# Attention's denominators brought together by transfers and VectorE instead of a matmul, and three other moves in the order

## The diff under test

The matmul with the selector `den_sel` goes. In its place GpSimd's queue copies the 32-row blocks of `den_sb` swapped in pairs into a new buffer `den_sw`, and VectorE adds the two; the reciprocals follow at kt 9 to 15 instead of 3 to 9, with the product, the high part and the low part later by as much or more. The quantising moves from kt 17 to 29 to kt 1 to 5 and 19 to 23, the first load of `wt` ahead of the last stores of stage one. After the last unit VectorE handles z tiles 0 and 1 first and the last denominators then, and SyncE no longer waits for them.

```diff
...
@@ -274,7 +272,7 @@
 
 
     QUANT_AT = {}
-    for j, kt0 in enumerate((17, 25)):
+    for j, kt0 in enumerate((1, 19)):
         for part in range(3):
             QUANT_AT[kt0 + 2 * part] = (j, part)
 
...
@@ -393,6 +391,8 @@
             e.dma_start(out=xob[t % 2][:], in_=x_all[t * 128:(t + 1) * 128, :]).then_inc(d_xo[t % 2], 16)
 
         load_pair(0)
+        e.wait_ge(s_gam, 64)
+        e.dma_start(out=wt[:], in_=ffn_src(0)[0]).then_inc(d_q2ld, 16)
         store_group(len(GROUPS) - 2)
         store_group(len(GROUPS) - 1)
         for p in range(HH // 2):
...
@@ -407,12 +407,10 @@
                 i, cols = quant_piece(n)
                 src, w, dst = ffn_src(i)
                 if cols.start == 0:
-                    if i == 0:
-                        e.wait_ge(s_gam, 64)
-                    else:
+                    if i >= 1:
                         e.wait_ge(v_q2, 2 * n)
                         e.wait_ge(d_q2st, 16 * i)
-                    e.dma_start(out=wt[:, 0:w], in_=src).then_inc(d_q2ld, 16)
+                        e.dma_start(out=wt[:, 0:w], in_=src).then_inc(d_q2ld, 16)
                 if cols.stop == w:
                     e.wait_ge(v_q2, 2 * (n + 1))
                     e.dma_start(out=dst, in_=wqt[:, 0:w]).then_inc(d_q2st, 16)
...
@@ -425,9 +423,6 @@
                 e.dma_start(out=a8(dst), in_=r3(srcx[c])).then_inc(d_cx[c % 2], 16)
 
         e.wait_ge(t_av, NT)
-        e.wait_ge(t_tail, NU)
-        e.wait_ge(v_at, NU)
-        e.wait_ge(s_at, NU)
         load_cxn(0)
         e.wait_ge(d_q2st, 16 * 40)
         e.dma_start(out=a8(wq1r), in_=wq1s).then_inc(d_w1, 16)
...
@@ -555,7 +550,7 @@
         def denominators(T):
             u, kt = divmod(T, 32)
             if kt == 0 and u >= 2:
-                e.wait_ge(v_rden, 4 * (u - 1))
+                e.wait_ge(s_den, u - 1)
             for half in range(2):
                 for j, aa in enumerate((a_hi(T, half), alo[T % 6][:, half * 512:(half + 1) * 512])):
                     r0 = 64 * half + 32 * j
...
@@ -563,16 +558,10 @@
                                   tile_position=(0, r0))
             mm.then_inc(t_av, 1)
 
-        def den_rows(u):
-            e.wait_ge(s_den, u + 1)
-            e.matmul(ps_den[u % 2], den_sel, den_sb[:], start=True, stop=True).then_inc(t_tail, 1)
-
         for T in range(0, NT + 2, 2):
             if T < NT:
                 scores(T)
                 scores(T + 1)
-            if T >= 34 and (T - 2) % 32 == 0:
-                den_rows((T - 2) // 32 - 1)
             if T >= 2:
                 values(T - 2)
                 values(T - 1)
...
@@ -584,8 +573,6 @@
         e.wait_ge(v_at, NU - 1)
         e.wait_ge(d_wo, 32)
         for t in range(NZ):
-            if t == 1:
-                den_rows(NU - 1)
             if t == 12:
                 e.wait_ge(v_at, NU)
             if t >= 2:
...
@@ -775,16 +762,21 @@
                 e.scalar_tensor_tensor(out=wqt[:, half], in0=wt[:, half], scalar=rc[:, 0:1], in1=wqt[:, half],
                                        op0=ALU.is_gt, op1=ALU.subtract, saturate=False).then_inc(v_q2, 1)
 
+        def den_sum(u):
+
+            e.wait_ge(d_sw, 64 * (u + 1))
+            e.tensor_add(out=den_sw[:], in0=den_sb[:], in1=den_sw[:]).then_inc(v_sum, 1)
+
         def rden_piece(u, j):
             if j == 0:
-                e.wait_ge(t_tail, u + 1)
+                e.wait_ge(v_sum, u + 1)
             cols = slice(128 * j, 128 * j + 128)
-            e.reciprocal(out=den_sb[:, cols], in_=ps_den[u % 2][:, cols]).then_inc(v_rden, 1)
+            e.reciprocal(out=den_sw[:, cols], in_=den_sw[:, cols]).then_inc(v_rden, 1)
 
         def product(u):
             e.wait_ge(v_rden, 4 * (u + 1))
             e.wait_ge(s_av, u + 1)
-            e.tensor_mul(out=av_sb[:], in0=av_sb[:], in1=den_sb[:]).then_inc(v_prod, 1)
+            e.tensor_mul(out=av_sb[:], in0=av_sb[:], in1=den_sw[:]).then_inc(v_prod, 1)
 
         def attn_low(u):
             p, qc = divmod(u, 4)
...
@@ -799,19 +791,17 @@
             e.scalar_tensor_tensor(out=alo[T % 6][:], in0=a32[T % 6][:], scalar=1.0 / HALF_UP,
                                    in1=a32[T % 6][:].bitcast(BF16)[:, 1:2048:2],
                                    op0=ALU.mult, op1=ALU.subtract).then_inc(v_alo, 1)
-            if u >= 1 and kt in (3, 5, 7, 9):
-                rden_piece(u - 1, (kt - 3) // 2)
-            if u >= 1 and kt == 11:
+            if u >= 1 and kt == 7:
+                den_sum(u - 1)
+            if u >= 1 and kt in (9, 11, 13, 15):
+                rden_piece(u - 1, (kt - 9) // 2)
+            if u >= 1 and kt == 17:
                 product(u - 1)
-            if u >= 1 and kt == 15:
+            if u >= 1 and kt == 25:
                 attn_low(u - 1)
             if kt in QUANT_AT:
                 j, part = QUANT_AT[kt]
                 quantise(2 * u + j, part)
-        for j in range(4):
-            rden_piece(NU - 1, j)
-        product(NU - 1)
-        attn_low(NU - 1)
 
 
         for t in range(NZ):
...
@@ -825,6 +815,13 @@
             for nh in range(2):
                 o = slice(nh * 512, (nh + 1) * 512)
                 e.tensor_add(out=zb[b][:, o], in0=xob[b][:, o], in1=zreg[b][:, o]).then_inc(v_z, 1)
+            if t == 1:
+
+                den_sum(NU - 1)
+                for j in range(4):
+                    rden_piece(NU - 1, j)
+                product(NU - 1)
+                attn_low(NU - 1)
 
 
         for c in range(OC):
...
@@ -942,7 +939,6 @@
         def evacuate(u):
             e.wait_ge(t_av, 32 * (u + 1))
             if u >= 1:
-                e.wait_ge(t_tail, u)
                 e.wait_ge(v_prod, u)
                 e.wait_ge(v_at, u)
             e.activation(out=den_sb[:], in_=ps_den[u % 2], func=AF.Copy).then_inc(s_den, 1)
...
@@ -967,7 +963,7 @@
                 evacuate(u - 1)
             if u >= 1 and kt == 3:
                 evacuate_av(u - 1)
-            if u >= 1 and kt == 13:
+            if u >= 1 and kt == 19:
                 attn_high(u - 1)
         evacuate(NU - 1)
         evacuate_av(NU - 1)
...
@@ -1010,6 +1006,12 @@
                 load_x(XT_AT[s] + 2)
             if s + 6 in GAM_AT:
                 load_gam(GAM_AT[s + 6])
+
+
+        for u in range(NU):
+            e.wait_ge(s_den, u + 1)
+            for r in (0, 32, 64, 96):
+                e.dma_start(out=den_sw[r:r + 32, :], in_=den_sb[r ^ 32:(r ^ 32) + 32, :]).then_inc(d_sw, 16)
 
     with nc.Block() as block:
         @block.sync
...
```

More of the change, by code:

```diff
@@ L34 @@
 HALF_UP = 1.0 + 0.0026
-C_ONE, C_EPS, C_EXPB, C_SEL, C_ID, C_ONES, C_N = 0, 1, 2, 4, 132, 260, 388
+C_ONE, C_EPS, C_EXPB, C_ID, C_ONES, C_N = 0, 1, 2, 4, 132, 260
 def _host_consts():
@@ L45, in _host_consts @@
     c[:, C_EXPB] = -SHIFT + math.log(HALF_UP)
-    for half in range(2):
-        c[64 * half, C_SEL + 64 * half: C_SEL + 64 * half + 64] = 1.0
-        c[64 * half + 32, C_SEL + 64 * half: C_SEL + 64 * half + 64] = 1.0
     c[:, C_ID:C_ID + 128] = np.eye(128, dtype=np.float32)
@@ L83, in build_nc @@
     R0_SZ = 65536
-    R1_SZ = 122880
+    R1_SZ = 124928
     R0B = SBTOP - R0_SZ
@@ L157, in build_nc @@
     den_sb = rb.take("den_sb", [128, 512], F32)
+    den_sw = rb.take("den_sw", [128, 512], F32)
     rc_ = Arena(R1B, R0B)
@@ L190, in build_nc @@
     d_kqv = [sem(f"d_kqv{i}") for i in range(2)]
+    d_sw = sem("d_sw")
     d_q2ld, d_q2st = sem("d_q2ld"), sem("d_q2st")
@@ L198, in build_nc @@
     t_xt, t_mm, t_tr = sem("t_xt"), sem("t_mm"), sem("t_tr")
-    t_gam, t_s, t_av, t_tail = sem("t_gam"), sem("t_s"), sem("t_av"), sem("t_tail")
+    t_gam, t_s, t_av = sem("t_gam"), sem("t_s"), sem("t_av")
     t_h, t_z, t_y = sem("t_h"), sem("t_z"), sem("t_y")
@@ L205, in build_nc @@
     v_gsum, v_gr = sem("v_gsum"), sem("v_gr")
-    v_qa, v_q2, v_alo, v_rden, v_prod, v_at = [sem(n) for n in (
-        "v_qa", "v_q2", "v_alo", "v_rden", "v_prod", "v_at")]
+    v_qa, v_q2, v_alo, v_sum, v_rden, v_prod, v_at = [sem(n) for n in (
+        "v_qa", "v_q2", "v_alo", "v_sum", "v_rden", "v_prod", "v_at")]
     v_hl, v_xb2, v_z, v_out = sem("v_hl"), sem("v_xb2"), sem("v_z"), sem("v_out")
@@ L216, in build_nc @@
     exp_bias = consts[:, C_EXPB:C_EXPB + 1]
-    den_sel = consts[:, C_SEL:C_SEL + 128]
     ident = consts[:, C_ID:C_ID + 128]
```

## The computation

```python
xn = _layernorm(x)                      # x: 4 x 4096 x 1024, float32
q, k, v = split(xn @ w_qkv)             # 16 heads of 64; q and k are scaled to norm 1
attn = softmax(q @ k.T * scale)         # per head, 4096 keys
a = (attn @ v) @ w_out + b_out
Wq = clip(round(W / (mean|W| + 1e-5)), -1, 1)      # for W1 and for W2
f = relu(xn @ Wq1.T + b1) @ Wq2.T + b2
out = x + a + f
```

## Where the time went without the edit

| | |
|---|---|
| median of three runs | 3793.9 us (3791.15 to 4008.27) |
| the profiled execution: time, span of its slowest core | 3805.75 us, 3803.9 us |
| TensorE, VectorE, ScalarE busy | 99%, 56%, 42% of the span |
| chain that ended last | 97% TensorE, 1% VectorE, 1% DMA |
| granted TensorE clock, mean, by core | 0.989 to 0.997 |
| TensorE in unit 8, last score pair's start to first value pair's, where no selector matmul stands between | 1417.01 to 1417.32 |
| TensorE's waits for the low parts `alo`, 1420 to 3040 us | 0.9 us in all |
| VectorE's wait for the last denominators, end of attention | 13.5 us |
| VectorE, one low part, one quantising piece | 1219 ns, 745 to 747 ns |
| the six loads of the next pair in unit 8, first issue | 1412.17 |
| landing of `wt`'s load in the last unit that begins with large loads | 15.9 us after issue |

### Its profile

How to read it: one execution, slowest core, us unless ns; L and a number is a source line. 1 busy time by engine, 2 the same in 40 slices (tenths; PEclk the granted TensorE clock), 3 DMA queues, 4 the chain that set the end, 5 groups by cost and what they waited for, 6 DMA issues and landing times.

```text
span 3803.9 us, 65768 instructions; the slowest of 8 cores (3780.2 to 3803.9 us)
## 1 busy us (share of the span) xinstructions
PE 3754.0 (99%) x25800; PEld 1597.7 (42%) x25800; DVE 2116.8 (56%) x2605; ACT 1599.0 (42%) x1972; POOL 50.8 (1%) x100
## 2 busy tenths in 40 slices
PE   7999999999999999999999999999989999999999
PEld 3444454444333333333333333333334444444444
DVE  6564464443688888888888888888722101011110
ACT  3323333332566666666666666666401303021120
POOL 0000000000000000000000000000000000000000
PEclk9899999999999999999999999999999999999999
DMA  6554343434302011020202102020153001010000
GB/s 174 145 150 144 121 117 108 128 117 131 101 29 84 29 46 45 24 84 29 75 22 80 33 22 77 29 82 19 34 176 122 1 34 34 23 45 12 34 1 34
DMA packets 116413, 265.56 MB, mean 70 GB/s; under 512 B 6928, under 2 KB 72592, under 8 KB 110736
## 3 DMA queue, kind: packets, MB, share of 16 engines
q1 hardware_dynamic: 102288, 211.01, 17.6%
q0 software_dynamic: 13824, 50.34, 4.7%
HBM read 181.63 MB, written 79.69 MB: 69 GB/s over the span
## 4 chain that ended last, share of the span: by engine, by line
PE 97%; DVE 1%; DMA 1%; SPq 0%; issue 0%; ACT 0%; DVEq 0%; ACTq 0%
PE ps_wa L502 11%; PE ps_wb L502 11%; PE ps_wa L538 10%; PE ps_wc L552 10%; PE ps_av L552 10%; PE ps_wb L538 9%; PE ps_wa L615 6%; PE ps_wc L630 6%; PE ps_wb L615 6%; PE ps_x L562 4%; PE ps_wc L562 3%; PE ps_av L630 3%; PE ps_x L630 3%; PE ps_wa L600 2%; PE ps_wb L600 2%; PE ps_wc L482 1%
## 5 line engine op out<-in xcount | busy, mean ns | idle before, releaser
L799 DVE SCALAR_TENSOR_TENSOR alo<-a 128x1024 bf16<-128x1024 f32 x1024 | 1206.4, 1219 | 297.9 <-ACT a L964 297.0
L964 ACT ACTIVATE a<-ps_wa,consts 128x1024 f32<-128x1024 f32 x512 | 570.1, 1114 | 590.4 <-PE ps_wa L538 589.3
L964 ACT ACTIVATE a<-ps_wb,consts 128x1024 f32<-128x1024 f32 x512 | 567.0, 1107 | 0.2 <-PE ps_wb L538 0.2
L986 ACT ACTIVATE hh_sb<-ps_wa,b1cs 128x512 bf16<-128x512 f32 x64 | 44.0, 687 | 638.0 <-PE ps_wa L615 638.0
L834 DVE SCALAR_TENSOR_TENSOR hl_sb<-h32b,hh_sb 128x512 bf16<-128x512 f32 x128 | 88.7, 693 | 358.0 <-ACT h32b L988 358.0
L552 PE MATMUL ps_av<-a,vph 128*64 128x512 bf16 x1024 | 206.3, 400 | 0.9 <-DVE alo L799 0.9
L552 PE MATMUL ps_wc<-a,vph 128*64 128x512 bf16 x1024 | 206.6, 401 | 0.0
L538 PE MATMUL ps_wa<-qph,kth 64*128 64x512 f16 x1024 | 200.2, 388 | 1.9 <-ACT a L964 1.4
L552 PE MATMUL ps_wc<-a,vpl 128*64 128x512 bf16 x1024 | 199.4, 387 | 0.0
L552 PE MATMUL ps_av<-a,vpl 128*64 128x512 bf16 x1024 | 199.3, 387 | 0.0
L502 PE MATMUL ps_wa<-wkvh,xth 128*128 128x512 bf16 x512 | 197.7, 386 | 0.1
(11 more groups left out here) (158 smaller groups left out, 6176.6 us busy)
## 6 DMA issues: line engine op xcount, KB each, us to landing
xnat<-x_all POOLq DMA_DIRECT2D x32, 512.0 KB, 5.8
wt<-W1T POOLq DMA_DIRECT2D x32, 512.0 KB, 6.4
wt<-W2T POOLq DMA_DIRECT2D x32, 512.0 KB, 5.9
wt<-W1T SPq DMA_DIRECT2D x8, 2048.0 KB, 15.4
wt<-W2T SPq DMA_DIRECT2D x32, 512.0 KB, 3.6
wst<-w_qkv SPq DMA_DIRECT2D x12, 1024.0 KB, 8.5
kscr_hi<-stg_h SPq DMA_DIRECT2D x16, 512.0 KB, 3.3
kscr_lo<-stg_l SPq DMA_DIRECT2D x16, 512.0 KB, 5.2
```

The costliest lines, as they stand in the source:

```text
L799: e.scalar_tensor_tensor(out=alo[T % 6][:], in0=a32[T % 6][:], scalar=1.0 / HALF_UP, in1=a32[T % 6][:].bitcast(BF16)[:, 1:2048:2], op0=ALU ...
L964: e.activation(out=a32[T % 6][:], in_=ps_s[T % 2][:], func=AF.Exp, scale=1.0 / (QKS * QKS), bias=exp_bias).then_inc(s_exp, 1)
L986: e.activation(out=hh_sb[:, ft * CH:(ft + 1) * CH], in_=hslots[ft % 4], func=AF.Relu, bias=b1c[:, ft:ft + 1])
```

## Expected

TensorE, busy 99% of the span, was taken to bound the kernel: 3793.9 us, less 44 for the selector matmul and the z-stage wait, plus 151 of stalls, gives 3901 us, range 3868 to 3925.

## Timing with the edit

The kernel now needs 3.2% more time.

The changed kernel is slower by 3.2%: ratio 1.0316, 95% interval 1.0283 to 1.0349. Its profiled execution took 3919.57 us and a further one 3907.99 us, against 3791.15 to 3798.96 us of the kernel before.

The account below looks back on a forecast made before the run.

Parts of the forecast that it names:

- The main cause: Attention, kt=1 of seven units: VectorE stands still for wt's load, with low parts TensorE needs behind it; +151 us.
- The queue: SyncE's queue, every fourth unit: wt's load issued behind the next pair's six loads; unit 8's lands 21.9 us later.
- The gain in attention: Between scores and values in attention: without the selector matmul TensorE saves 1.06 us, 31 times, 33 us.
- The gain in the z stage: End of attention, behind z tile 1: VectorE's 13.5 us wait goes, and with it TensorE's 10.9 us.
- The swaps: In attention: the swaps and VectorE's added sum, asked for some 10 us after the eviction, should stay hidden.

## Looking back

### Why the prediction was right in direction and size, and which step missed

- **The main cause.** The loss was forecast as VectorE standing still, low parts behind it, at the first quantising piece of seven units, because the load of the weights (`wt`) is issued behind the next pair's 5 MB (in the last of the seven behind the output projection's weights) and those wait for the unit before to end. That is what happened: TensorE waited seven times for a low part, 151.3 us in the slowest core and 140.8 to 151.3 over the eight, where +151 was forecast; in the slowest core each of the seven came within 1.7 us of its forecast (24.3 us three times, 20 three times, 18). It is shown from both sides. With the quantising put back and the rest of the change kept, the kernel took 3738.63 us, against 3787.97 before; with the quantising moved alone, on the kernel before, it was 1.0373 times as slow. With only the load of `wt` moved ahead of the pair's loads the quantising could stay early and the kernel took 3738.43 us: the load landed 8.9 us after its issue instead of about 23.
- **The queue.** In unit 8 of the changed kernel `wt` came last because it was issued last: the pair's loads from 1409.07, `wt` at 1413.03, there at 1436. The Trainium skill, "DMA: Bandwidth & Descriptors", section on queues, rings and completion order, says that SyncE's queue owns one row of rings, one on each DMA engine, and that each DMA engine consumes its descriptors in ring order; the 8.9 against 23 us of the two orders agree.
- **The gain in attention.** The selector matmul was priced at 1.06 us, 31 times, 33 us. With the stalls taken away attention took 1727.9 us instead of 1760.9: 33.0 us.
- **The gain in the z stage: size nearly right, path wrong.** The step read: VectorE's 13.5 us wait for the last selector matmul goes, and with it TensorE's 10.9 us. The stage gained 12.9 us (180.3 to 167.4 in one core). But with only SyncE's three waits dropped from the kernel before, VectorE still waited 13.48 us, TensorE not at all, and the stage was down to 168.5 us. TensorE's wait came by SyncE's queue: it waited 11.3 us for that selector matmul and 5.8 us for VectorE's tail, and only then, at 2751 us, issued 8 MB of loads, with the x tile for the third z tile behind them, which landed 27 us after VectorE was ready; with the loads begun at attention's end it landed 11.5 us after, soon enough for TensorE. VectorE's wait mattered as a part of what held SyncE; what VectorE's new order gains with SyncE's waits kept, no run shows. The last 1.1 us, from 168.5 to 167.4, is the size of the thirty-second selector matmul, which stood in this stage and was left out of the sum.
- **A term that was missing: the slow restart.** Behind each of the seven stalls TensorE's granted clock was 0.50, the lower of its two levels (1.2 GHz), where it had been 1.00 while TensorE was busy. From the first value matmul behind a stall to that of the next pair of tiles it took 5.2 to 6.5 us instead of 3.90, so a restart cost 1.3 to 2.6 us, 12.0 us over the seven. The Trainium skill, "TensorE: Matmul & The Clock Gate", on the clock gate, says that an array that has been idle runs at 1.2 GHz and that 512 columns then start 426.7 ns apart; the trace's 0.41 to 0.43 us agree. The kernel before showed it at the full price too: after its wait of 10.9 us its z matmuls from 2787.25 lasted 0.63 us instead of 0.38.
- **The sum.** Attention in the slowest core: 1760.9 before, less the 33.0 of the run with the quantising put back, plus 151.3 of stalls and 12.0 of restarts, is 1891.2, and 1891.2 was measured. Forecast 3901 us, measured 3908 to 3920: the restarts add 12 us that the forecast put at nothing and the z stage gave 2 us more than was counted for it; the rest is what the clock of single cores does from run to run, 19 us in the slowest core of the longer run.
- **The swaps.** They were said to stay hidden. With the stalls gone VectorE waited 0.7 to 1.4 us for them in all attention and TensorE not at all, though beside the pair's loads they took 7.5 us.

### What to carry to other kernels

When work on an in-order engine moves earlier, follow its operands' loads back through the issuing queue: one that stands behind bulk loads which wait for a later event sets the new floor, and moving that one load can be worth as much as moving the work back (here some 170 us either way, to 3738.43 and 3738.63 us). Price a stall of TensorE with its restart, here 1.3 to 2.6 us beyond the wait itself. And when a wait ends by a late input, look at what held the queue that loads it, and follow that back too.

### What the runs showed that was not expected

- After every stall of 19 to 25 us TensorE came back at a granted clock of 0.50, which cost 1.3 to 2.6 us each time; the old z stage paid the same after 10.9 us, about 1.8 us by its matmuls (eight and a half steps of 0.43 instead of 0.22).
- With the quantising moved alone, on the kernel before, VectorE took a reciprocal and a quantising piece between the same low parts, at kt 3 and 5 of each unit. Attention grew by 146.7 us, of which stalls were 134.1 and restarts 12.2, so next to nothing is left for these tiles. That the six buffers between the engines take it up is argued, not tested.
- Quantising early gained nothing by itself: with its load in time the kernel took 3738.43 us, with the quantising back in its old place 3738.63 us.
